# Other places in the common order for the transposes, evictions, weights, products with V and the mean-square chain of an attention and soft-MoE layer on eight cores

## The chip, the cores and the metric

The kernel runs on the 8 cores of one Trainium2 chip. Each core computes one element of a batch of 8 (512 tokens of width 256), with all weights; the cores exchange nothing. A core has TensorE (PE, matrix products, and PEld for its weight loads), VectorE (DVE), ScalarE (ACT), GpSimd (POOL) and SyncE (SP, which here only issues DMAs). The metric is the device time of the slowest core in microseconds (us).

## The reference, cut to what matters

```
Q, K, V = X @ Wq.T, X @ Wk.T, X @ Wv.T              # 16 heads; Q and K of two branches of 16, V of 32
A1, A2 = causal scores of branch 1 and 2, scaled
attn = softmax(A1) - lam * softmax(A2)              # per head, 512 x 512
O = attn @ V
O = O / sqrt(mean(O*O) + eps) * rms_scale * 0.2     # per head
x = layernorm(X + O.concat @ Wo.T)
xn, sn = rmsnorm(x), rmsnorm(slot_embeds)           # 8 experts of 128 slots
logits = xn @ sn.T
slots = softmax(logits over tokens).T @ xn
eo = gelu(slots @ w1 + b1) @ w2 + b2                # per expert
out = layernorm(x + softmax(logits over slots) @ eo)
```

## The kernel before

A core goes through two parts. The first is attention, about 150 us; the second is the soft mixture of experts, which the change doesn't touch.

Attention is cut into 16 heads in 4 groups (`hg`) of 4. The causal scores of a head, 4 query tiles of two branches, are cut into 5 **units** that each fill one PSUM bank (`S_UNITS`): unit 0 and 1 are query tile 3 of either branch (512 columns), 2 and 3 are 384 + 128 columns, and 4 is query tile 1 of both branches (256 + 256). There are four such banks.

Every engine walks through one and the same list, `ORDER`, and executes those steps of it that are its own. So the list is the program order of every engine at once, and semaphores do the rest. `attention_order()` makes the list. Its steps, by the names that the text uses, with the lines of the kernel before:

- **S(h, u)**: PE computes the scores of unit u of head h (L533) and adds the mask (L543). It waits until the bank is free, that is for the exponentials four units earlier. S runs 3 units ahead of E in the list.
- **E(h, u)**: DVE takes the row extremes (L994; L990 for unit 4), ACT computes the exponentials with them as bias (L773) into `prob` and sums the rows.
- **CR, CW, CD(h)**: when all five units are done, DVE inverts the second branch's row sums (L1004), makes `weight` (L1009), and multiplies the second branch's probabilities of query tiles 3 and 2 by it (L1015). POOL multiplies those of tiles 0 and 1 (L873); it waits for `weight` alone.
- **T(h, u)**, u = 0, 1, 2: PE transposes and sums both branches in 8, 8 and 4 products (L558), into two banks in turn. T(h, 0) waits for the multiplications of both engines, and each T for the eviction two transposes earlier: T(h, 0) for TE(h-1, 1), T(h, 1) for TE(h-1, 2), T(h, 2) for TE(h, 0).
- **TE(h, u)** copies a transposed unit from PSUM to `attn_t`. Units 0 and 2 are ACT's (L781), unit 1 is DVE's (L1000).
- **PW, PV(hg, j)**: the products with V of a group of four heads (L579), in the order j = 0, 1, 3, 2 of key tiles. PW is the first half of j = 0.
- **OC, OS, MS, MR, RW, RT, RX(hg)**: the mean-square chain of a group. DVE copies O out of PSUM (L1019), ACT squares it (L787), PE takes the means (L591), DVE adds eps (L1024), POOL takes the power -1/2 (L903), DVE spreads it over 512 columns (`inv_wide`, L1038), PE transposes it (L598), DVE multiplies (L1043).
- **Q0 to QK, QH, QL**: projection of the queries and keys of groups 2 and 3 on PE (L506), the copy on ACT (L756) and the remainder on DVE (L950, L953), which SP stores to DRAM and loads again as `q_stack` and `k_stack`. **NH, NL**: POOL splits the slot matrix (L892, L894).

A place in the list is written as h.u, "in the slot after E(h, u)". S of the unit three further on stands ahead of E(h, u). After E(15, 4) a written-out list ends the attention; it is the same before and after.

Of the kernel before, what the change touches and what calls it, by code (L numbers as in the profile page):

```python
# [27 lines left out]
H, DH, DV = 16, 16, 32  # L28
E, S, HID = 8, 128, 1024
HD = H * DV  # L30
P = 128
NT, DC, HG, HC = N // P, D // P, HD // P, HID // P
GH = H // HG
# [17 lines left out]
NU = len(S_UNITS)  # L51
S_BANKS, S_AHEAD = 4, 3
# [11 lines left out]
PV_ORDER = (0, 1, 3, 2)  # L64
# [3 lines left out]
SN_PIECES = 4  # L68
# [6 lines left out]
N_LOADS = 2 * sum(len(x) for x in STACK_PARTS)  # L75


def attention_order():

    first, second = ([(kind, hg, b) for b in range(2) for kind in ("Q0", "Q1", "Q2", "QK", "QH", "QL")] for hg in range(2))  # L90
    order = first + [("SS", 0, 0)] + second + [(kind, j, 0) for j in range(NT) for kind in ("V", "VE")]
    order += [("NS", 0, 0)] + [(kind, n // 2, n % 2) for n in range(SN_PIECES) for kind in ("SN", "SE")]
    slots = {}

    def at(h, u, *step):
        slots.setdefault((h + u // NU, u % NU), []).append(step)

    for h in range(H):
        for u, (make, take) in enumerate(((10, 12), (11, 13), (13, 14))):
            at(h + make // NU, make % NU, "T", h, u)  # L100
            at(h + take // NU, take % NU, "TE", h, u)
        at(h + 1, 1, "CR", h, 0)
        at(h + 1, 2, "CW", h, 0)
        at(h + 1, 4, "CD", h, 0)
    at(0, 2, "LD", 0, 0)
    at(0, 4, "LA", 0, 0)
    for n in range(SN_PIECES):
        at(H // 2 + 2 * n, 3, "NH", n, 0)
        at(H // 2 + 2 * n + 1, 3, "NL", n, 0)
    for hg in range(2, HG):  # L110
        for b in range(2):
            for kind, u in (("Q0", 1), ("Q1", 2), ("Q2", 3), ("QK", 4), ("QH", 5), ("QL", 6)):
                at(2 * hg - 3 + b, u, kind, hg, b)
    for hg in range(HG - 2):

        for k, j in enumerate(PV_ORDER):
            if k == 0:
                at(GH * hg + 6 + k, 0, "PW", hg, j)
            at(GH * hg + 6 + k, 3 if k == 0 else 0, "PV", hg, j)
        h = GH * hg + 6 + NT - 1  # L120
        for step, u in (("OC", 3), ("OS", 4), ("MS", 7), ("MR", 9), ("RW", 12), ("RT", 13), ("RX", 14)):
            at(h + u // NU, u % NU, step, hg, 0)

    for k, j in enumerate(PV_ORDER):
        if k == 0:
            at(H - 2, 0, "PW", HG - 2, j)
        at(H - 2 + k // 2, 1 + k % 2 * 2, "PV", HG - 2, j)

    scores = [("S", h, u) for h in range(H) for u in range(NU)]
    order += scores[:S_AHEAD]  # L130
    for n, (_, h, u) in enumerate(scores):
        order += scores[n + S_AHEAD:n + S_AHEAD + 1] + [("E", h, u)] + slots.pop((h, u), [])

    a, b, p, q = H - 2, H - 1, HG - 2, HG - 1
    assert set(step for steps in slots.values() for step in steps) == {
        (kind, h, u) for h in (a, b) for u in range(NTU) for kind in ("T", "TE")} | {
        (kind, b, 0) for kind in ("CR", "CW", "CD")}
    return order + [
        ("WR", 0, 0), ("WR", 1, 0), ("CR", b, 0), ("T", a, 0), ("CW", b, 0), ("T", a, 1), ("OC", p, 0), ("TE", a, 0),
        ("CD", b, 0), ("TE", a, 1), ("T", a, 2), ("TE", a, 2), ("OS", p, 0), ("WR", 2, 0), ("T", b, 0), ("MS", p, 0),  # L140
        ("MR", p, 0), ("T", b, 1), ("TE", b, 0), ("TE", b, 1), ("T", b, 2), ("PW", q, 0), ("PV", q, 0), ("TE", b, 2),
        ("SQ", 0, 0), ("PV", q, 1), ("PV", q, 3), ("PV", q, 2), ("WR", 3, 0), ("WO", 0, 0), ("OC", q, 0), ("OS", q, 0),
        ("RW", p, 0), ("MS", q, 0), ("RT", p, 0), ("MR", q, 0), ("WO", 0, 1), ("RX", p, 0), ("RW", q, 0), ("RT", q, 0),
        ("WO", 1, 0), ("WO", 1, 1), ("RX", q, 0), ("WO", p, 0), ("WO", p, 1), ("WO", q, 0), ("WO", q, 1)]


ORDER = attention_order()
MISC = [x for x in ORDER if x[0] in ("QK", "V", "SN", "MS", "RT")]

# [1061 lines left out]
```

How the kernel before makes its waits and increments, by code:

```python
            @block.sync  # L428
# [5 lines left out]
                def load_stack(hg, b):  # L434
                    n = 2 * hg + b
                    sp.wait_ge(stage_out[n % 2], 32 * (n // 2 + 1))
                    if hg >= 2:
                        sp.wait_ge(scores_ready, s_seq(GH * (hg - 1) - 1, NU - 1) + 1)
                    else:
                        sp.wait_ge(stacks_zero[b], hg + 1)
                    view = qk_scr[hg, b].rearrange("h m r n -> m r h n")
                    for m in range(2):
                        for k, parts in STACK_PARTS[b]:
                            rows = slice(64 * m + DH * k, 64 * m + DH * (k + parts.stop - parts.start))
                            stack = (q_stack[hg % 2][rows, m], k_stack[hg % 2][rows])[b]
                            sp.dma_start(stack.bitcast(F32), view[m, DH * parts.start:DH * parts.stop])\
                                .then_inc(stack_in[hg % 2], 16)
                for kind, a, b in ORDER:
                    if kind != "QL":
                        continue
                    n = 2 * a + b
                    for part, made in enumerate((qk_hi, staged)):
                        sp.wait_ge(made, n + 1)
                        sp.dma_start(qk_scr[a, b].rearrange("h m (l r) n -> l (h m) r n", l=2)[part],
                                     stage[n % 2][:, part, :].bitcast(F32)).then_inc(stage_out[n % 2], 16)
                    if b == 1:
# [11 lines left out]
                sp.wait_ge(scores_ready, NU * H)
                for e in range(W_EARLY, E):
```

## Time and profile before

| | |
|---|---|
| median of 3 runs | 269.29 us (269.16 to 269.3) |
| the profiled execution, device time | 269.57 us |
| its span on the slowest core (core 5), first to last instruction | 267.8 us |
| the spans of the 8 cores | 264.1 to 267.8 us |
| mean granted TensorE clock of core 5 | 0.947 |
| busy share of the span | PE 85%, DVE 73%, ACT 59%, POOL 28% |

The profile is of one execution, and of core 5 where nothing else is said. In the timeline a row is one or several instructions of one engine: start and busy time in us, engine, line, operation, what it writes and reads with shapes, and in square brackets how long the engine had been idle ahead of it and who ended the wait. TensorE's instructions overlap, so that the time one costs is better read from the starts of two neighbours than from its own duration.

### The profile page before, as it was taken

How to read it: one execution, taken by the hardware profiler on the slowest of the kernel's cores; microseconds unless marked ns; L12 is line 12 of the kernel's file. 1: busy time of each engine (PE TensorE's matmuls, PEld its weight loads, DVE VectorE, ACT ScalarE, POOL GpSimd, SP SyncE). 2: the span in 40 equal slices, each digit the busy share in tenths (PEclk: the TensorE clock that was granted, in tenths of full speed). 3: DMA queues.
4: the chain of work that ended last, by engine and by line, in shares of the span. 5: the costliest groups of instructions: out<-in, count | busy, mean ns of one | idle time of the engine just before them, and what ended most of it. 6: DMA issues, size and time to landing. Idle time of an engine off the chain costs nothing.

```text
span 267.8 us, 4390 instructions; the slowest of 8 cores (264.1 to 267.8 us)
## 1 busy us (share of the span) xinstructions
PE 226.6 (85%) x1560; PEld 182.6 (68%) x1560; DVE 196.8 (73%) x410; ACT 158.1 (59%) x446; POOL 73.8 (28%) x97
## 2 busy tenths in 40 slices
PE   0896488995989887987999877998999799999990
PEld 0752256773766666665678665777999799899990
DVE  2164468882687888899784457785799999999955
ACT  1103367782798878787875214784856399795100
POOL 5018001110122323842265128000000029094003
PEclk9998956998699999999999997999999999999996
DMA  6979779996950930000049950000049798000002
GB/s 171 306 225 187 126 202 156 315 346 196 169 173 7 175 61 2 1 1 2 0 143 310 306 188 1 0 0 2 0 130 302 214 308 296 11 0 0 2 1 78
DMA packets 10966, 34.27 MB, mean 128 GB/s; under 512 B 1600, under 2 KB 2624, under 8 KB 8640
## 3 DMA queue, kind: packets, MB, share of 16 engines
q1 hardware_dynamic: 10080, 31.17, 43.7%
q10 hardware_dynamic: 864, 2.82, 3.2%
q8 instruction: 12, 0.20, 0.3%
q14 instruction: 10, 0.08, 0.1%
HBM read 29.26 MB, written 4.72 MB: 127 GB/s over the span
## 4 chain that ended last, share of the span: by engine, by line
PE 39%; DVE 30%; DMA 15%; ACT 10%; issue 3%; POOL 2%; SPq 0%; POOLq 0%; DVEq 0%; ACTq 0%
DMA qk_scr<-stage 9%; PE psum L558 8%; ACT prob L773 6%; DVE w_lo L1120 5%; PE psum L533 4%; PE psum L506 4%; DMA k_stack<-qk_scr 3%; PE psum L579 3%; DVE h_hi L1112 3%; DVE max_run L1124 3%; DVE h_lo L1113 2%; DMA x_t<-in_x_t 2%; DVE neg_max L994 2%; DVE logits L1143 2%; PE psum L614 2%
## 5 line engine op out<-in xcount | busy, mean ns | idle before, releaser
L773 ACT ACTIVATE prob<-psum,neg_max 128x512 f32<-128x512 f32 (+3 forms) x128 | 66.6, 538 | 19.3 <-DVE neg_max L994 12.9
L533 PE MATMUL psum<-k_stack,q_stack 128*128 128x512 f32 (+3 forms) x128 | 42.3, 405 | 14.8 <-ACT prob L773 12.6
L994 DVE TENSOR_REDUCE neg_max<-psum 128x1 f32<-128x384 f32 (+1 forms) x96 | 44.1, 500 | 6.3 <-PE psum L543 5.5
L558 PE MATMUL psum<-ident,prob 128*128 128x128 f32 x320 | 43.2, 276 | 0.0
L533 PEld LDWEIGHTS psum<-k_stack,q_stack 128*128 128x128 f32 x128 | 23.0, 208 | 27.9 <-ACT prob L773 22.8
L873 POOL TENSOR_TENSOR prob<-prob,weight 128x128 f32<-128x128 f32 (+1 forms) x32 | 15.9, 517 | 79.5 <-DVE weight L1009 79.5
L558 PEld LDWEIGHTS psum<-ident,prob 128*128 128x128 f32 x320 | 36.2, 143 | 0.8 <-issue 0.4
L689 PE MATMUL psum<-slots_t,w 128*128 128x128 f32 x256 | 30.0, 275 | 0.9 <-ACT slots_t L817 0.9
L689 PEld LDWEIGHTS psum<-slots_t,w 128*128 128x128 f32 x256 | 29.3, 192 | 1.2 <-issue 1.1
L773 ACT ACTIVATION_READ_ACCUMULATOR prob<-psum,neg_max 128x1 f32 x128 | 27.5, 215 | 0.0
L506 PE MATMUL psum<-x_t,w_qk 128*128 128x256 f32 x64 | 21.0, 456 | 7.4 <-DMA x_t<-in_x_t 7.4
L543 PE MATMUL psum<-mask_b,ident_b 128*128 128x256 bf16 (+1 forms) x80 | 22.5, 281 | 0.0
L845 ACT ACTIVATE w_hi<-w 128x1024 fp32r<-128x1024 f32 x16 | 16.1, 1058 | 9.6 <-PE psum L702 7.4
L1120 DVE TENSOR_TENSOR w_lo<-w,w_hi 128x1024 fp32r<-128x1024 f32 x16 | 21.4, 1380 | 0.2 <-ACT w_hi L845 0.2
L827 ACT ACTIVATE h_sb<-psum,b_sb 128x128 f32<-128x128 f32 x64 | 17.9, 374 | 5.5 <-PE psum L689 5.5
L700 PE MATMUL psum<-w_hi,h_hi 128*128 128x256 f32 x64 | 18.8, 293 | 0.7 <-DVE h_lo L1113 0.6
L506 PEld LDWEIGHTS psum<-x_t,w_qk 128*128 128x128 f32 x64 | 13.4, 235 | 8.6 <-DMA x_t<-in_x_t 7.4
L781 ACT ACTIVATE attn_t<-psum 128x512 f32<-128x512 f32 (+1 forms) x33 | 16.5, 502 | 3.3 <-PE psum L558 3.3
L701 PE MATMUL psum<-w_lo,h_hi 128*128 128x256 f32 x64 | 18.1, 283 | 0.0
L702 PE MATMUL psum<-w_hi,h_lo 128*128 128x256 f32 x64 | 18.1, 282 | 0.0
L756 ACT ACTIVATE stage<-psum 128x512 fp32r<-128x512 f32 x8 | 4.8, 604 | 22.1 <-DMA qk_scr<-stage 13.2
L1000 DVE COPY attn_t<-psum 128x512 f32<-128x512 f32 x15 | 10.3, 686 | 9.4 <-PE psum L558 9.4
(139 smaller groups left out, 461.1 us busy)
## 6 DMA issues: line engine op xcount, KB each, us to landing
w<-in_w SPq DMA_DIRECT2D x16, 1024.0 KB, 9.2
qk_scr<-stage SPq DMA_DIRECT2D x16, 256.0 KB
q_stack<-qk_scr SPq DMA_DIRECT2D x8, 256.0 KB, 5.6
k_stack<-qk_scr SPq DMA_DIRECT2D x8, 256.0 KB, 7.0
slot_raw<-in_slot ACTq DMA_DIRECT2D x1, 1024.0 KB, 12.1
q_stack<-qk_scr SPq DMA_DIRECT2D x8, 128.0 KB, 4.6
k_stack<-qk_scr SPq DMA_DIRECT2D x8, 128.0 KB, 7.5
b_sb<-in_b SPq DMA_DIRECT2D x1, 1024.0 KB, 12.3
```

What stands on the lines that cost most here:

```text
L506: last = mm(misc_bank(n)[:, cols], w_qk[:, a, b, c, :], x_t[:, c, cols], start=c == 0, stop=c == DC - 1)
L533: mm(s_bank(n)[:, col:col + KEYS[qt]], q_stack[hg % 2][:, branch, a % GH, P * qt:P * qt + P], k_stack[hg % 2][:, a % GH, 0:KEYS[qt]], star ...
L543: mm(out, ident_b[:], mask_b[:, 0:blocks, :], start=False, stop=True, skip_group_check=True)\
L558: last = mm(t_bank(n)[:, col + P * (qt - j):col + P * (qt - j) + P], prob[a % P_SLOTS][:, branch, P_COL[qt] + P * j:P_COL[qt] + P * j + P] ...
L689: last = mm(h_bank(n)[:, S * q:S * q + S], w1_sb[k][:, c, P * hc:P * hc + P], slots_t[:, c, S * e:S * e + S], start=c == 0, stop=c == DC - 1)
L700: mm(eo_bank(e), hi, w2_hi[e % 2][:, hc, :], start=hc == 0, stop=False)
L701: mm(eo_bank(e), hi, w2_lo[k][:, hc, :], start=False, stop=False)
L702: last = mm(eo_bank(e), lo, w2_hi[e % 2][:, hc, :], start=False, stop=hc == HC - 1)
L773: last = ac(prob[a % P_SLOTS][:, branch, P_COL[qt]:P_COL[qt] + KEYS[qt]], s_bank(n)[:, col:col + KEYS[qt]], ACT.Exp, scale=-1.0, bias=neg_ ...
L827: last = ac(h_sb[e % 2][:, hc, :], h_bank(n)[:, S * q:S * q + S], ACT.Gelu, bias=b1_sb[:, e, hc:hc + 1])
L994: last = v.tensor_reduce(neg_max[:, a, branch, qt:qt + 1], s_bank(n)[:, col:col + KEYS[qt]], AX.X, ALU.min)
L1120: v.tensor_tensor(w2_lo[e % W_SLOTS][:, 4 * k:4 * k + 4, :], w2, w2_hi[e % 2][:, 4 * k:4 * k + 4, :].bitcast(F32), ALU.subtract).then_inc( ...
```

## The change

The places in the list are no longer worked out by `at(...)`. Four tables give them as numbers: a head's steps in units of the list from the head's first unit, a group's steps from the group's first head. What stands at n to n + 1 goes behind E number n, in the order of the numbers. The steps themselves, their instructions, buffers and semaphores are the same, and so are S, E and the list after E(15, 4).

```diff
+HEAD_STEPS = (("CR", 0, 6.0), ("CW", 0, 8.5), ("CD", 0, 9.1), ("T", 0, 10.7), ("TE", 0, 11.2), ("T", 1, 11.4),
+              ("T", 2, 13.1), ("TE", 1, 14.3), ("TE", 2, 14.8))
+GROUP_STEPS = (("PW", 0, 29.8), ("PV", 0, 33.2), ("PV", 1, 37.5), ("PV", 3, 42.1), ("PV", 2, 44.5), ("OC", 0, 47.4),
+               ("OS", 0, 49.3), ("MS", 0, 50.1), ("MR", 0, 52.2), ("RW", 0, 55.9), ("RT", 0, 56.9), ("RX", 0, 59.4))
+LATE_PV = (("PW", 0, 67.1), ("PV", 0, 69.5), ("PV", 1, 72.7), ("PV", 3, 73.4), ("PV", 2, 73.5))
...
-    for h in range(H):
-        for u, (make, take) in enumerate(((10, 12), (11, 13), (13, 14))):
-            at(h + make // NU, make % NU, "T", h, u)
-            at(h + take // NU, take % NU, "TE", h, u)
-        at(h + 1, 1, "CR", h, 0)
-        at(h + 1, 2, "CW", h, 0)
-        at(h + 1, 4, "CD", h, 0)
...
-            at(GH * hg + 6 + k, 3 if k == 0 else 0, "PV", hg, j)
-        h = GH * hg + 6 + NT - 1
-        for step, u in (("OC", 3), ("OS", 4), ("MS", 7), ("MR", 9), ("RW", 12), ("RT", 13), ("RX", 14)):
-            at(h + u // NU, u % NU, step, hg, 0)
...
+    steps += [(NU * h + at, (kind, h, b)) for h in range(H) for kind, b, at in HEAD_STEPS]
+    steps += [(NU * GH * hg + at, (kind, hg, b)) for hg in range(HG - 2) for kind, b, at in GROUP_STEPS]
...
-        order += scores[n + S_AHEAD:n + S_AHEAD + 1] + [("E", h, u)] + slots.pop((h, u), [])
+        order += scores[n + S_AHEAD:n + S_AHEAD + 1] + [("E", h, u)] + [step for at, step in steps if n <= at < n + 1]
```

Seen from head h, whose units are being scored: CW(h-1) goes from slot h.2 to h.3, TE(h-2, 0) from h.2 to h.1, and TE(h-2, 1) from h.3 to h.4, behind CD(h-1). T, CR, CD and TE(h-2, 2) keep their places among S and E. PV of j = 1 and 3 goes from slot .0 to .2 of its head, PV of j = 2 from .0 to .4 of the head before, PW from .0 to .4 of the head before. OC, MS, MR, RW and RT come one or two slots earlier. The last PVs of group 2 come up to five slots earlier (15.1 and 15.3 to 14.3).

DVE, in heads 10 and 11. `attn_t_100` is TE(8, 1), `prob_97` is head 9's, so L1015 is CD(9); the line numbers of the changed kernel are 26 lower. Before:

```order
L1009 SCALAR_TENSOR_TENSOR weight_64<-row_sum,neg_lam,inv_sum_63 128x4
L994 TENSOR_REDUCE neg_max<-psum 128x1 x2
L1000 COPY attn_t_100<-psum 128x512
L990 TENSOR_REDUCE neg_max<-psum 128x2
L1015 TENSOR_SCALAR prob_97<-prob_97,weight_64 128x512
L1015 TENSOR_SCALAR prob_97<-prob_97,weight_64 128x384
L1024 TENSOR_TENSOR mean_sq<-psum,eps_sum 128x16
L994 TENSOR_REDUCE neg_max<-psum 128x1 x2
L1004 RECIPROCAL inv_sum_63<-row_sum 128x4
L994 TENSOR_REDUCE neg_max<-psum 128x1 x2
L1009 SCALAR_TENSOR_TENSOR weight_64<-row_sum,neg_lam,inv_sum_63 128x4
L1038 COPY inv_wide<-inv_rms 128x512
```

And now:

```order
L998 TENSOR_TENSOR mean_sq<-psum,eps_sum 128x16
L968 TENSOR_REDUCE neg_max<-psum 128x1 x2
L983 SCALAR_TENSOR_TENSOR weight_64<-row_sum,neg_lam,inv_sum_63 128x4
L964 TENSOR_REDUCE neg_max<-psum 128x2
L989 TENSOR_SCALAR prob_97<-prob_97,weight_64 128x512
L989 TENSOR_SCALAR prob_97<-prob_97,weight_64 128x384
L974 COPY attn_t_100<-psum 128x512
L968 TENSOR_REDUCE neg_max<-psum 128x1
L1012 COPY inv_wide<-inv_rms 128x512
L968 TENSOR_REDUCE neg_max<-psum 128x1
```

The copy `attn_t_100` stood ahead of the reduction of unit 4 and now stands behind it and behind both multiplications; `weight` stands behind the reductions of unit 3; `mean_sq` is made before unit 3 of head 10, and `inv_wide` after unit 0 of head 11.

ACT, in head 11. `prob_99` is head 11's, `attn_t_101` is TE(9, 0) and TE(9, 2). Before:

```order
L773 ACTIVATE prob_99,row_sum<-psum,neg_max 128x512 x2
L773 ACTIVATE prob_99,row_sum<-psum,neg_max 128x384
L773 ACTIVATE prob_99,row_sum<-psum,neg_max 128x128
L781 ACTIVATE attn_t_101<-psum 128x512
L773 ACTIVATE prob_99,row_sum<-psum,neg_max 128x384
```

And now:

```order
L747 ACTIVATE prob_99,row_sum<-psum,neg_max 128x512 x2
L755 ACTIVATE attn_t_101<-psum 128x512
L747 ACTIVATE prob_99,row_sum<-psum,neg_max 128x384
L747 ACTIVATE prob_99,row_sum<-psum,neg_max 128x128
L747 ACTIVATE prob_99,row_sum<-psum,neg_max 128x384
```

The eviction of transposed unit 0 moved from behind the exponentials of unit 2 to ahead of them.

POOL, around the power of group 0. `prob_97` is CD(9), `prob_98` is CD(10). Before:

```order
L892 CAST sn_hi<-sn_t 128x512
L873 TENSOR_TENSOR prob_97<-prob_97,weight_64 128x128
L873 TENSOR_TENSOR prob_97<-prob_97,weight_64 128x256
L899 TENSOR_SCALAR w_o<-w_o,rms_col 128x1024
L903 TENSOR_TENSOR inv_rms<-mean_sq,powers 128x16
L894 TENSOR_TENSOR sn_lo<-sn_t,sn_hi 128x512
L873 TENSOR_TENSOR prob_98<-prob_98,weight_64 128x128
```

And now:

```order
L873 TENSOR_SCALAR w_o<-w_o,rms_col 128x1024
L877 TENSOR_TENSOR inv_rms<-mean_sq,powers 128x16
L866 CAST sn_hi<-sn_t 128x512
L847 TENSOR_TENSOR prob_97<-prob_97,weight_64 128x128
L847 TENSOR_TENSOR prob_97<-prob_97,weight_64 128x256
L868 TENSOR_TENSOR sn_lo<-sn_t,sn_hi 128x512
```

The power and the cast now stand ahead of POOL's share of CD(9), behind which they stood.

## Rows read from the trace of the kernel before

**Rows 1.** Chain that ended last, heads 8 and 9: start, us, what.

```profile
87.85 0.61 DVE neg_max L990
88.48 1.03 ACT prob L773 x4
89.56 0.50 PE psum L533 x2
90.18 0.87 PE psum L558 x8
91.41 0.43 PE psum L533 x2
91.97 0.89 PE psum L558 x8
92.88 0.69 DVE attn_t L1000
```

**Rows 2.** Timeline of ACT, head 6.

```profile
77.27 0.42 ACT L781 ACTIVATE attn_t<-psum 128x256 f32<-128x256 f32 x1
...
80.80 0.45 ACT L773 ACTIVATE prob<-psum,neg_max 128x128 f32<-128x128 f32 x1
...
82.33 0.48 ACT L773 ACTIVATE prob<-psum,neg_max 128x256 f32<-128x256 f32 x1 [0.99 <-DVE neg_max L990]
...
83.24 0.38 ACT L781 ACTIVATE attn_t<-psum 128x256 f32<-128x256 f32 x1
```

**Rows 3.** Timeline of DVE, heads 8 and 9.

```profile
93.49 0.68 DVE L990 TENSOR_REDUCE neg_max<-psum 128x2 f32<-128x512 f32 x1
94.08 0.81 DVE L1015 TENSOR_SCALAR prob<-prob,weight 128x512 f32<-128x512 f32 x2
...
96.86 0.75 DVE L994 TENSOR_REDUCE neg_max<-psum 128x1 f32<-128x384 f32 x2
98.82 0.69 DVE L1000 COPY attn_t<-psum 128x512 f32<-128x512 f32 x1 [1.21 <-PE psum L558]
99.43 0.68 DVE L1019 COPY o_sb<-psum 128x512 f32<-128x512 f32 x1
```

**Rows 4.** Timeline of PE, heads 10 and 11, and the means (L591).

```profile
105.46 1.01 PE L591 MATMUL psum<-head_mean,o_sq 128*128 128x4 f32 x8
...
107.82 0.51 PE L533 MATMUL psum<-k_stack,q_stack 128*128 128x384 f32 x2
...
109.62 0.85 PE L579 MATMUL psum<-attn_t,v_sb 128*32 128x384 f32 x8
110.40 0.50 PE L533 MATMUL psum<-k_stack,q_stack 128*128 128x256 f32 x2
...
112.85 0.60 PE L598 MATMUL psum<-ident,inv_wide 128*128 128x128 f32 x4
```

**Rows 5.** Stretches: us, busy time and count of each engine, PEclk, DMA share, GB/s.

```profile
76.00:131.00 55.00, 47.85 (x400) 35.08 (x398) 45.41 (x113) 46.01 (x165) 19.87 (x31) 1.00 0.20 46
```

**Rows 6.** Timeline of POOL and of DVE around the powers, ACT behind them.

```profile
107.59 2.94 POOL L903 TENSOR_TENSOR inv_rms<-mean_sq,powers 128x16 f32<-128x16 f32 x1 [1.77 <-DVEq L1028]
110.50 1.28 POOL L894 TENSOR_TENSOR sn_lo<-sn_t,sn_hi 128x512 fp32r<-128x512 f32 x1
...
109.53 0.21 DVE L1009 SCALAR_TENSOR_TENSOR weight<-row_sum,neg_lam,inv_sum 128x4 f32<-128x4 f32 x1
110.57 1.50 DVE L1038 COPY inv_wide<-inv_rms 128x512 f32<-128x512 f32 x1 [0.82 <-POOL inv_rms L903]
...
152.42 0.43 DVE L1038 COPY inv_wide<-inv_rms 128x512 f32<-128x512 f32 x1
...
112.77 0.58 ACT L773 ACTIVATE prob<-psum,neg_max 128x384 f32<-128x384 f32 x1 [1.53 <-DVE neg_max L994]
```

**Rows 7.** Timeline of ACT: head 4, unit 4 of heads 5 and 15.

```profile
64.24 0.60 ACT L756 ACTIVATE stage<-psum 128x512 fp32r<-128x512 f32 x1 [4.04 <-DMA qk_scr<-stage]
...
76.37 0.49 ACT L773 ACTIVATE prob<-psum,neg_max 128x256 f32<-128x256 f32 x1
...
139.42 0.47 ACT L773 ACTIVATE prob<-psum,neg_max 128x256 f32<-128x256 f32 x1 [0.17 <-DVE neg_max L990]
```

More of the change, by code:

```diff
@@ L75 @@
 N_LOADS = 2 * sum(len(x) for x in STACK_PARTS)
+HEAD_STEPS = (("CR", 0, 6.0), ("CW", 0, 8.5), ("CD", 0, 9.1), ("T", 0, 10.7), ("TE", 0, 11.2), ("T", 1, 11.4),
+              ("T", 2, 13.1), ("TE", 1, 14.3), ("TE", 2, 14.8))
+GROUP_STEPS = (("PW", 0, 29.8), ("PV", 0, 33.2), ("PV", 1, 37.5), ("PV", 3, 42.1), ("PV", 2, 44.5), ("OC", 0, 47.4),
+               ("OS", 0, 49.3), ("MS", 0, 50.1), ("MR", 0, 52.2), ("RW", 0, 55.9), ("RT", 0, 56.9), ("RX", 0, 59.4))
+QK_STEPS = (("Q0", 0.3), ("Q1", 1.3), ("Q2", 2.3), ("QK", 3.3), ("QH", 4.3), ("QL", 5.3))
+QK_FROM = {(2, 0): 6, (2, 1): 11, (3, 0): 16, (3, 1): 21}
+OTHER_STEPS = (("LD", 0, 0, 2.5), ("LA", 0, 0, 4.5))
+LATE_PV = (("PW", 0, 67.1), ("PV", 0, 69.5), ("PV", 1, 72.7), ("PV", 3, 73.4), ("PV", 2, 73.5))
 def attention_order():
@@ L92, in attention_order @@
     order += [("NS", 0, 0)] + [(kind, n // 2, n % 2) for n in range(SN_PIECES) for kind in ("SN", "SE")]
-    slots = {}
-    def at(h, u, *step):
-        slots.setdefault((h + u // NU, u % NU), []).append(step)
-    for h in range(H):
-        for u, (make, take) in enumerate(((10, 12), (11, 13), (13, 14))):
-            at(h + make // NU, make % NU, "T", h, u)
-            at(h + take // NU, take % NU, "TE", h, u)
-        at(h + 1, 1, "CR", h, 0)
-        at(h + 1, 2, "CW", h, 0)
-        at(h + 1, 4, "CD", h, 0)
[L105 to L118, printed above, removed]
-            at(GH * hg + 6 + k, 3 if k == 0 else 0, "PV", hg, j)
-        h = GH * hg + 6 + NT - 1
-        for step, u in (("OC", 3), ("OS", 4), ("MS", 7), ("MR", 9), ("RW", 12), ("RT", 13), ("RX", 14)):
-            at(h + u // NU, u % NU, step, hg, 0)
[L124 to L127, printed above, removed]
+    steps = [(at, (kind, a, b)) for kind, a, b, at in OTHER_STEPS]
+    steps += [(NU * (H // 2 + 2 * n + k) + 3.4, (kind, n, 0)) for n in range(SN_PIECES) for k, kind in enumerate(("NH", "NL"))]
+    steps += [(NU * h + at, (kind, h, b)) for h in range(H) for kind, b, at in HEAD_STEPS]
+    steps += [(first + at, (kind, hg, b)) for (hg, b), first in QK_FROM.items() for kind, at in QK_STEPS]
+    steps += [(NU * GH * hg + at, (kind, hg, b)) for hg in range(HG - 2) for kind, b, at in GROUP_STEPS]
+    steps += [(at, (kind, HG - 2, b)) for kind, b, at in LATE_PV]
+    steps.sort(key=lambda x: x[0])
     scores = [("S", h, u) for h in range(H) for u in range(NU)]
@@ L131, in attention_order @@
     for n, (_, h, u) in enumerate(scores):
-        order += scores[n + S_AHEAD:n + S_AHEAD + 1] + [("E", h, u)] + slots.pop((h, u), [])
+        order += scores[n + S_AHEAD:n + S_AHEAD + 1] + [("E", h, u)] + [step for at, step in steps if n <= at < n + 1]
     a, b, p, q = H - 2, H - 1, HG - 2, HG - 1
-    assert set(step for steps in slots.values() for step in steps) == {
+    assert set(step for at, step in steps if at >= NU * H) == {
         (kind, h, u) for h in (a, b) for u in range(NTU) for kind in ("T", "TE")} | {
```

## The prediction

> **What bounds the kernel now.** I read the chain that ended last first. From the mid-60s to 131 us it repeats one ring, once a head [rows 1]: DVE's reduction of unit 4, ACT's exponentials of unit 4, PE's scores of unit 3 of the next head, the transposes T0, the scores of unit 4, the transposes T1, DVE's eviction of T1 (TE1), and again the reduction of unit 4. From one reduction at 87.85 to the end of the eviction at 93.57 that is 5.72 us, 0.36 of them a product with V that lies between T0 and the scores of unit 4 (from 91.05 to 91.41). The ring closes only because TE1 stands ahead of the reduction of unit 4 in DVE's order. The reader is to see that TE1 has nothing to do with unit 4: the data don't need the ring, the order does.
>
> The timelines say the same from the engines' side: ACT waits 0.99 us ahead of unit 4 for DVE [rows 2], DVE waits 1.21 us ahead of TE1 for PE [rows 3]. In the stretch 76 to 131 no engine is full: PE 47.9 of 55 us, ACT 46.0, DVE 45.4 [rows 5]. From unit 4 of head 5 to unit 4 of head 15 ACT needs 139.42 - 76.37 = 63.05 us, 6.3 a head [rows 7].
>
> Ahead of that, at 64.24, ACT is released by a store to DRAM after 4.04 us without work [rows 7]. What the change saves ahead of it is lost there; heads 0 to 3 are worth nothing.
>
> **What each engine needs for a head.** Without waits:
> - ACT: from one eviction of T2 at 77.27 to the end of unit 3 at 81.25, and from 82.33 to 83.24 for unit 4 [rows 2]: 4.9 us at most.
> - DVE: 93.49 to 97.61 (five units, weight, both multiplications) and 0.61 for TE1, which is 98.82 to 99.43 [rows 3]: 4.7 us. The mean-square chain adds per group two passes of 0.6 (OC, RX), a small one, and `inv_wide` at 0.43 to 1.50 [rows 3, 6]: up to 0.7 a head.
> - PE: from 107.82 to 112.85 with a product with V of 0.78 (109.62 to 110.40) in it [rows 4]: 4.25 us bare. The five products with V of a group have 1280 columns, at 0.78 for 384 some 2.6 us, 0.65 a head: 4.9. Means and transposes of the chain add 1.0 + 0.6 a group [rows 4]: 5.3.
>
> So the best is 4.9 a head in group 1, and 5.3 to 5.4 where the chain runs, against 6.3 now.
>
> **The change, part by part.**
> TE1 behind unit 4 and CD: the reduction of unit 4 then waits for its own scores alone. The ring falls to the two that are left. One is ACT's: end of unit 4's exponentials, scores of unit 3 (89.56 to 90.18, 0.62), T0 (0.87), TE0, then units 2, 3 and 4, that is 0.1 to start + 0.62 + 0.87 + 3.3 (a TE0 of 0.5, two units of 0.95 and one of 0.91 [rows 2]) = 4.9. The other is DVE's: unit 4 (0.59), multiplications (0.8), TE1 (0.6), the next T0 (0.9) which needs that bank, scores of unit 4 (0.5): 3.4 [rows 1, 3]. Neither is over ACT's own work, so TE1's late place costs nothing; the cover is the 1.5 us by which the second is shorter.
>
> TE0 one unit earlier on ACT: after unit 1 ACT comes to it at 0.3 + 0.67 + 0.67 = 1.6 us behind unit 4, and T0 is ready at 0.1 + 0.62 + 0.87 = 1.6. It is even; a product with V in front of T0 would turn it into a wait, and the change takes it out of there. At head 5 TE0 fills a wait that ACT has anyway: 0.47 us saved once.
>
> CW one or two units later: POOL's multiplication (about 1 us) ends some 2.5 us behind the exponentials of unit 4, T0 of that head is wanted 3 us later. Nothing, but POOL now works when DVE multiplies: bounded by 0 and 1.07 a head, since a DVE copy that met a POOL instruction took 1.50 instead of 0.43 [rows 6]. I take 0.1, as DVE has 0.2 to 0.5 us a head to spare and meets it seldom while it waits for the scores of unit 4.
>
> The products with V: same work. From between T0 and the scores of unit 4 (on the ring) to places where PE waits for a bank.
>
> The chain: now `inv_wide` waits 0.82 us for the power, takes 1.50 and then holds back unit 3, for which ACT waits 1.53 [rows 6]. Then: the means stand ahead of T(8, 0), which PE reaches about 0.9 us later, so head 10 costs 4.9 + 0.5 (square) + 0.4 = 5.8. The power starts two slots earlier and ends about when DVE gets to `inv_wide`, behind unit 0 of head 11. The copy is behind POOL's cast and multiplication then, so I keep 1.50 and not 0.43; unit 1 is late by 0.8: head 11 costs 5.8, head 12 with RX 5.3.
>
> **The sum.** Unit 4 of head 5 at 75.9 (76.37 - 0.47). Head 6: 5.1, since DVE lags there. Heads 7 to 9: 5.05 each (PE with its products). Heads 10, 11, 12, 13: 5.8, 5.8, 5.3, 5.05. Head 14 has the means and three products with V: 5.9; head 15 `inv_wide`, its transposes and the wait for T0 behind them: 6.0. Together 54.1, so unit 4 of head 15 begins at 130.0 instead of 139.42: 9.4 us. Three engines at 90 to 100% don't interlock without losses; 0.1 us for each of ten heads takes 1.0 off: 8.4. What follows, the written-out list and the experts, is PE's and DVE's own work behind that and moves as a whole; the expert weights are requested after the last scores and move with them. 269.57 - 8.4 = 261.2 for the profiled execution. That one is 0.3 above the median of the runs, so 260.9 there.
>
> Ends: all heads at their busiest engine (4 x 4.9 + 6 x 5.4 = 52.0) gives 11.5 us, 257.8. POOL meeting DVE's multiplication in every head for 1.07 less the 0.3 to spare, 0.8 instead of the 0.1 assumed, would take back 7 us in ten heads; in the four of group 1, where DVE has more to spare, about half: some 5, so 266.
>
> **Rivals.**
> 1. The power blocks DVE. DVE's CD(9) and CD(13) now fall into the 2.94 us of a power, which they did not: the mean is ready two units earlier, CD comes 1.4 us later, so up to 1.5 us of blocking each. For it: the copy at 110.57 began 0.07 after POOL's subtraction and took 1.50. Against it: `weight` at 109.53, with two operands in SBUF, ran inside the power in 0.21 [rows 6]. If so, two times 1.5 less what is to spare: 2.4 us, 263.3. The Trainium skill, SBUF — State Buffer, section "Who interferes with whom", says that GpSimd holds the port pair that it shares with VectorE for its whole instruction, and that `tensor_scalar` in its two-port mode and instructions with two SBUF inputs are blocked fully. By that rule this rival is certain; the trace agrees for the copy and disagrees for `weight`.
> 2. Balance. PE, DVE and ACT get into each other's way more than 0.1 a head, and POOL meets DVE: 5.7 a head on average, 57 us: 5 to 5.5 us saved, 264.2.
> 3. Nothing gained: the wait only moves. T(h, 0) now waits for both multiplications and TE1 behind them; if a head's TE0 on ACT had to wait for that each time, by the 1.4 that the ring lost, all stays at 6.3: 269.3. Against it is the 1.5 us of cover above.
> 4. Slower: the second ring (3.4) with something new in it. TE1 is behind DVE's multiplication; were that blocked in every head, the next T0, the scores and unit 4 behind it would be late. It decides from 6.3 - 3.4 = 2.9 us more; a meeting with POOL costs 1.07, only the power (2.94) is of that size, and it comes twice. With 0.1 above it in each head: 270.3.
>
> **How the numbers follow.** The forecast 0.60 (258.5 to 262.5), rival 1 0.15, rival 2 0.15, rival 3 0.03, rival 4 0.03, and 0.04 for a larger gain. The first three and the last are faster by far more than 0.2%, which is about what a measurement here can tell from no change: faster 0.94, within 0.2% 0.03, slower 0.03. The range reaches over rivals 1 and 2: 258.3 to 265.0.
>
> **What would show it.** TE1 should no more be waited for by a reduction; ACT's wait ahead of unit 4 (0.99) should be gone and its idle time between 76 and 130 fall to 3 us or less; heads 6 to 9 at 5.0 to 5.1; `inv_wide` still near 1.5; CD(9) at 0.8, or over 2 for rival 1; unit 4 of head 15 near 131 on core 5, and the 118 us behind the end of attention as before. A POOL multiplication that T0 waits for, or a slower clock of PE in a new pause, would make it wrong.

## The result, and the profile after

The changed kernel takes 261.18 us (median of 5 runs, 260.48 to 269.96), the kernel before, on the same chip, 269.3 us. The ratio is 0.9692, with a 95% interval from 0.9661 to 0.9723: 8.3 us less by the ratio, 8.4 were forecast. (The ratio leaves out runs in which the cores of a die were granted a lower clock.) The profiled execution took 260.48 us, its cores 256.3 to 258.7 us, against 264.1 to 267.8.

The first view is the chain that ended last, in heads 6 and 7 and then 9 to 11 of core 5; it answers to [rows 1]. Columns: start, us, what.

```profile
78.23 0.60 DVE neg_max L964
78.83 1.06 DVE prob L989 x2
79.89 0.60 DVE attn_t L974
80.49 1.20 DVE neg_max L968 x2
81.77 1.30 DVE neg_max L968 x4
83.07 0.13 DVE weight L983
83.20 0.60 DVE neg_max L964
83.81 1.42 DVE prob L989 x2
...
94.78 1.61 DVE prob L989 x2
...
103.03 1.04 POOL prob L847 x2
104.07 0.14 issue
104.21 1.06 PE psum L532 x8
```

The ring through DVE, ACT and PE is gone. From 75.5 to 99 nearly the whole chain is one engine: DVE does unit 4, its multiplications, TE1, units 0 to 3, the weight, and unit 4 again, with hardly a pause. From 104.2 on it is PE in the same way, until the end of attention. So the bound is no longer a loop of waits but first DVE's and then PE's own work.

The stretch 76 to 131, which answers to [rows 5]:

```profile
76.00:131.00 55.00, 53.59 (x466) 41.25 (x465) 53.62 (x128) 50.60 (x180) 25.89 (x35) 1.00 0.20 44
```

PE rose from 47.9 to 53.6 of 55 us, DVE from 45.4 to 53.6, ACT from 46.0 to 50.6. ACT's timeline, which answers to [rows 2]:

```profile
79.48 0.40 ACT L747 ACTIVATE prob<-psum,neg_max 128x128 f32<-128x128 f32 x1
79.82 0.51 ACT L747 ACTIVATE prob<-psum,neg_max 128x256 f32<-128x256 f32 x1
80.27 0.52 ACT L747 ACTIVATE prob<-psum,neg_max 128x256 f32<-128x256 f32 x1
...
86.51 0.69 ACT L747 ACTIVATE prob<-psum,neg_max 128x512 f32<-128x512 f32 x1 [0.35 <-DVE neg_max L968]
```

Unit 4 follows unit 3 at once; the 0.99 us are gone. What ACT still waits for is unit 0, behind DVE's longer multiplications.

DVE and POOL, which answer to [rows 3] and [rows 6]:

```profile
78.75 1.14 DVE L989 TENSOR_SCALAR prob<-prob,weight 128x512 f32<-128x512 f32 x2
94.70 2.01 DVE L989 TENSOR_SCALAR prob<-prob,weight 128x512 f32<-128x512 f32 x2
100.85 0.80 DVE L989 TENSOR_SCALAR prob<-prob,weight 128x512 f32<-128x512 f32 x2
102.77 0.47 DVE L1012 COPY inv_wide<-inv_rms 128x512 f32<-128x512 f32 x1
```

```profile
78.31 0.97 POOL L847 TENSOR_TENSOR prob<-prob,weight 128x128 f32<-128x128 f32 x2 [4.00 <-DVE weight L983]
95.32 1.17 POOL L873 TENSOR_SCALAR w_o<-w_o,rms_col 128x1024 f32<-128x1024 f32 x1
99.44 2.94 POOL L877 TENSOR_TENSOR inv_rms<-mean_sq,powers 128x16 f32<-128x16 f32 x1 [2.95 <-DVEq L1002]
103.03 1.03 POOL L847 TENSOR_TENSOR prob<-prob,weight 128x128 f32<-128x128 f32 x2
```

DVE's pair of multiplications takes 1.14 us where POOL's runs beside it, 2.01 where POOL's multiplication and then `w_o` do, and 0.80 inside POOL's power. `inv_wide` takes 0.47 instead of 1.50.

PE and ACT behind that, in head 11, and unit 4 of heads 5 and 15 with what follows, which answer to [rows 4] and [rows 7]:

```profile
104.21 1.06 PE L532 MATMUL psum<-ident,prob 128*128 128x128 f32 x8 [0.82 <-POOL prob L847]
105.31 0.60 ACT L755 ACTIVATE attn_t<-psum 128x512 f32<-128x512 f32 x1 [0.66 <-PE psum L532]
73.17 0.68 DVE L964 TENSOR_REDUCE neg_max<-psum 128x2 f32<-128x512 f32 x1
128.28 0.69 DVE L964 TENSOR_REDUCE neg_max<-psum 128x2 f32<-128x512 f32 x1
129.82 1.03 PE L580 MATMUL psum<-x_res,ident 128*128 128x256 f32 x4
148.15 0.43 DVE L1034 BATCH_NORM_STATS2 stat<-psum 128x6 f32<-128x256 f32 x1 [3.20 <-PE psum L588]
```

From DVE's unit 4 of head 5 to that of head 15 is 128.28 - 73.17 = 55.11 us. This **stretch of ten heads** serves as the measure below. It leaves out the wait for the DRAM store, which differs by some us between cores and executions, and it repeats: before it is 63.32 to 63.36 on seven cores (64.91 on core 1, median 63.35), after 55.11 to 55.14 on all eight, and 55.09 to 55.14 when the changed kernel ran again.

Core 1 of before shows why the median is taken. Its head 6 took 7.82 us instead of 6.25, its other nine heads 57.09 together, as on the other cores. The columns of these stretches are those of [rows 5], and PEclk, the granted TensorE clock in parts of full speed, stands behind the brackets:

```profile
76.00:77.00 1.00, 1.00 (x7) 0.95 (x7) 1.00 (x6) 1.00 (x3) 0.00 (x0) 0.50 0.53 205
78.00:79.00 1.00, 1.00 (x9) 0.20 (x8) 0.00 (x0) 0.94 (x4) 0.11 (x1) 0.50 0.50 193
```

From 76 to nearly 80 us TensorE was granted half speed, its level of 1.2 GHz, after three waits for ACT of 1.07, 0.25 and 0.29 us; core 0 had the same three and kept its clock. In six of the runs below, one to three cores are longer in the same way, by 1.0 to 1.6 us.

### The profile page after: what moved, and what is told of

Same layout as the page of the kernel before. It is cut to its first block, busy times and chain, and to the rows that moved or that the text cites. A ratio compares the mean times of both kernels' runs of the same rounds, so it can differ in the third digit from the quotient of the medians.

```text
span 258.7 us, 4390 instructions; the slowest of 8 cores (256.3 to 258.7 us)
## 1 busy us (share of the span) xinstructions
PE 222.5 (86%) x1560; PEld 182.3 (70%) x1560; DVE 198.0 (77%) x410; ACT 157.9 (61%) x446; POOL 74.7 (29%) x97
## 4 chain that ended last, share of the span: by engine, by line
DVE 37%; PE 37%; DMA 15%; ACT 5%; issue 4%; POOL 2%; SPq 0%; POOLq 0%; DVEq 0%; ACTq 0%
DMA qk_scr<-stage 9%; DVE neg_max L968 7%; PE psum L532 6%; DVE w_lo L1094 5%; PE psum L480 4%; PE psum L507 3%; DMA w_qk<-in_w_qk 3%; DVE h_hi L1086 3%; DVE max_run L1098 3%; DVE prob L989 3%; DMA k_stack<-qk_scr 3%; PE psum L553 3%; DVE h_lo L1087 3%; DVE logits L1117 2%; PE psum L588 2%
## 5 line engine op out<-in xcount | busy, mean ns | idle before, releaser
L747 ACT ACTIVATE prob<-psum,neg_max 128x512 f32<-128x512 f32 (+3 forms) x128 | 65.8, 538 | 9.9 <-DVE neg_max L968 9.4
L507 PE MATMUL psum<-k_stack,q_stack 128*128 128x512 f32 (+3 forms) x128 | 40.8, 387 | 8.3 <-ACT prob L747 7.0
L968 DVE TENSOR_REDUCE neg_max<-psum 128x1 f32<-128x384 f32 (+1 forms) x96 | 43.3, 498 | 5.9 <-PE psum L517 5.0
L532 PE MATMUL psum<-ident,prob 128*128 128x128 f32 x320 | 42.6, 274 | 0.8 <-POOL prob L847 0.8
L507 PEld LDWEIGHTS psum<-k_stack,q_stack 128*128 128x128 f32 x128 | 21.9, 197 | 19.9 <-ACT prob L747 14.0
L517 PE MATMUL psum<-mask_b,ident_b 128*128 128x256 bf16 (+1 forms) x80 | 21.4, 268 | 0.0
L989 DVE TENSOR_SCALAR prob<-prob,weight 128x512 f32<-128x512 f32 (+1 forms) x32 | 18.9, 629 | 0.0
```

Source lines behind the costliest of these rows:

```text
L507: mm(s_bank(n)[:, col:col + KEYS[qt]], q_stack[hg % 2][:, branch, a % GH, P * qt:P * qt + P], k_stack[hg % 2][:, a % GH, 0:KEYS[qt]], star ...
L517: mm(out, ident_b[:], mask_b[:, 0:blocks, :], start=False, stop=True, skip_group_check=True)\
L532: last = mm(t_bank(n)[:, col + P * (qt - j):col + P * (qt - j) + P], prob[a % P_SLOTS][:, branch, P_COL[qt] + P * j:P_COL[qt] + P * j + P] ...
L747: last = ac(prob[a % P_SLOTS][:, branch, P_COL[qt]:P_COL[qt] + KEYS[qt]], s_bank(n)[:, col:col + KEYS[qt]], ACT.Exp, scale=-1.0, bias=neg_ ...
L968: last = v.tensor_reduce(neg_max[:, a, branch, qt:qt + 1], s_bank(n)[:, col:col + KEYS[qt]], AX.X, ALU.min)
L989: last = v.tensor_scalar(p2, p2, weight2[:, a, qt:qt + 1], None, ALU.mult)
```

## The experiments

All are made with the tables of the changed kernel, which can also write out the order of before. The stretch is the median over the eight cores of the profiled execution.

| kernel | stretch, us | ratio of times to before (95% interval) |
|---|---|---|
| before | 63.35 | 1 |
| chain_only | 62.68 | 1.0006 (0.9988 to 1.0024) |
| pv_only | 60.25 | 0.9883 (0.9832 to 0.9934) |
| not_te1 | 59.39 | 0.987 (0.9766 to 0.9974) |
| only_group | 58.27 | none; one run, 264.98 us |
| only_te1 | 57.34 | 0.9824 (0.9709 to 0.9939) |
| cw_latest | 55.99 | 0.9766 (0.9725 to 0.9807) |
| te0_late | 55.19 | 0.9714 (0.9682 to 0.9746) |
| changed kernel | 55.12 | 0.9692 (0.9661 to 0.9723) |
| after_again (the same) | 55.12 | 0.9695 (0.966 to 0.973) |
| te1_and_group | 54.80 | 0.972 (0.9683 to 0.9757) |
| means_behind | 54.80 | none; one run, 261.38 us |
| cw_early, cw_early_5 | 53.55, 53.56 | 0.9651 (0.9564 to 0.9739), 0.9628 (0.9588 to 0.9669) |

**TE1 alone.** Order of before, with

```diff
-("TE", 1, 13.05), ("TE", 2, 14.0)
+("TE", 2, 14.8), ("TE", 1, 14.9)      # behind CD at 14.6
```

TE2 stays in its slot.

> The order of before with one move: DVE's eviction TE1 goes behind the reduction of unit 4 and behind both multiplications. Theory A (the ring through TE1 set the pace and its removal is the gain): the pace falls from 6.3 to about 5.4 us a head, 5.0 where no mean-square step lies in the way; 262.5 us. Theory B (the gain came mostly from taking the products with V and OC out of the ring): the products with V still delay the scores of unit 4, so 265 to 268.

Measured: 57.34 us, 6.0 less than before, and a ratio of 0.9824. Theory A's pace of 5.4 a head would be 54, so it explains most of the stretch, not all; the whole time (264.8 to 265.6 us) lies by the near edge of theory B's range and not at A's 262.5. What remains in the way are the products with V, which still delay the scores of unit 4, and `inv_wide`. Core 0, DVE, heads 7 and 11:

```profile
85.06 0.69 DVE L963 TENSOR_REDUCE neg_max<-psum 128x2 f32<-128x512 f32 x1 [0.95 <-PE psum L516]
85.67 0.81 DVE L988 TENSOR_SCALAR prob<-prob,weight 128x512 f32<-128x512 f32 x2
105.43 1.50 DVE L1011 COPY inv_wide<-inv_rms 128x512 f32<-128x512 f32 x1 [0.23 <-POOL inv_rms L876]
```

**All but TE1.** The changed kernel, with

```diff
-("TE", 1, 14.3)
+("TE", 1, 13.7)
```

> The changed kernel with TE1 put back between the reductions of unit 3 and unit 4. The ring is closed again, but nothing lies in it: 0.61 + 1.03 + 0.62 + 0.87 + 0.56 + 0.89 + 0.69 = 5.3 us a head from the rows of before. Theory A: slower than the changed kernel by 3 us or more, 264 and above. Theory B: the changed kernel ran at 5.5 a head, so a ring of 5.3 costs nothing, 261 within 1 us.

Measured: 59.39, so TE1's place is worth 4.3 us in the changed kernel; theory B in its strong form fell. Heads 6 to 8 ran at 5.2, as the ring of 5.3 said. From head 9 on they ran at 6.0 to 6.4. In head 8 DVE's pair met POOL's subtraction and took 1.86, and the chain of heads 9 and 10 also holds a product with V and the means; how much of the slowdown each of these makes is not shown. Core 2, DVE, head 8:

```profile
89.29 0.69 DVE L973 COPY attn_t<-psum 128x512 f32<-128x512 f32 x1 [0.45 <-PE psum L531]
90.50 1.86 DVE L988 TENSOR_SCALAR prob<-prob,weight 128x512 f32<-128x512 f32 x2
```

**The steps of a group alone, then its two halves.** Order of before with the changed kernel's GROUP_STEPS and LATE_PV; the halves take PW and PV, or OC to RX, from them.

> The order of before for the steps of a head, and the new places for the steps of a group alone (products with V, OC, OS, MS, MR, RW, RT). Theory A: the ring stays, little is gained, 267 to 269. Theory B: the ring without the products with V takes 5.3 to 5.4 us a head, most of the gain is here: 262 to 264.

> The order of before with the products with V (PW and PV) alone at their new places. In the ring they took 0.36 to 0.78 us a head. All steps of a group together took 58.27 for the stretch of ten heads (before 63.35). If the products with V are the larger part of it: 60.0. If the mean-square chain is: 62.

> The order of before with OC, OS, MS, MR, RW and RT alone at their new places. OC leaves the ring (0.6, twice), the wait for the power (0.82) and inv_wide (1.50 to about 0.45) go away or meet other work: 2 to 3 us of 63.35, so 61, if the chain's places count by themselves; no less than 63 if the ring hides them.

Measured: 58.27, 60.25 and 62.68. The products with V bring 3.1 us of 63.35 by leaving the ring, as their rows said; the chain's places 0.7 instead of the 2 to 3 expected, a little more than if the ring hid them (no less than 63), and nothing in the whole time. Together they bring 5.1, more than 3.1 + 0.7. In pv_only the ring shows bare; core 0, the chain that ended last:

```profile
78.20 0.69 DVE attn_t L973
78.90 0.61 DVE neg_max L963
...
79.53 1.03 ACT prob L746 x4
...
80.60 0.50 PE psum L506 x2
...
81.23 0.87 PE psum L531 x8
...
82.47 0.89 PE psum L531 x8
...
83.38 0.69 DVE attn_t L973
```

83.38 - 78.20 is 5.18 us a head, with nothing between T0 and the scores of unit 4. In chain_only `inv_wide` still stands at 1.39 on the chain, behind a multiplication of 1.29.

**TE0 back.** The changed kernel with `("TE", 0, 12.0)` for 11.2.

> The changed kernel with ACT's eviction TE0 back behind the exponentials of unit 2. From unit 4 of head 5 to unit 4 of head 15 before took 63.35 us and the changed kernel 55.12. Theory (DVE and PE set the pace, ACT has 0.5 us a head to spare): no difference, 55.1 within 0.5. Rival (TE0's place was worth what its row takes, 0.48, in each head that PE's T2 waits for): 57 to 60.

Measured: 55.19. TE0's new place is worth 0.07 us, nothing.

**CW earlier and later.** The changed kernel with `("CW", 0, 7.6)`, its old slot, or `("CW", 0, 9.05)`, behind unit 4, for 8.5.

> The changed kernel with the weights CW back in slot 2, ahead of the reductions of unit 3, so that POOL's multiplication (0.97 us) is over before DVE's begins. In the changed kernel DVE's pair took 1.06 to 1.61 us instead of 0.73 and DVE is on the path without a gap from 75 to 99. If that meeting costs what the rows say: the pair back at 0.8 in heads 5 to 8, 1 to 2.5 us less than the changed kernel, 259.5. Rival: PE is as full (4.9 of 5.3 us a head), nothing gained, 261.

> The changed kernel with the weights CW still later, behind the reduction of unit 4, so that POOL's multiplication (0.97 us) begins with DVE's. The dose to the run with CW early: there DVE's pair took 0.80 and the stretch 53.55, in the changed kernel 1.14 and 55.12. If the meeting costs DVE its overlap: pair 1.5 to 1.8, 0.4 to 0.6 us more in each of five to ten heads, 58 to 60. Rival (POOL gives way when DVE comes first, or PE hides it): 55 to 56.

Measured: 53.55, 55.12, 55.99 with CW early, as changed, and latest. DVE's pair takes 0.80, 1.14 and 1.41 us in heads 5 and 6. DVE of cw_early (core 0), then of cw_latest (core 0), then POOL of both:

```profile
77.30 0.80 DVE L988 TENSOR_SCALAR prob<-prob,weight 128x512 f32<-128x512 f32 x2
```

```profile
80.44 1.41 DVE L988 TENSOR_SCALAR prob<-prob,weight 128x512 f32<-128x512 f32 x2
```

```profile
76.19 0.97 POOL L846 TENSOR_TENSOR prob<-prob,weight 128x128 f32<-128x128 f32 x2 [3.67 <-DVE weight L982]
```

```profile
80.49 1.15 POOL L846 TENSOR_TENSOR prob<-prob,weight 128x128 f32<-128x128 f32 x2 [4.21 <-DVE weight L982]
```

POOL is done at 77.16 before DVE's pair begins at 77.30, or begins 0.05 us behind it. The dose is there and has the size of the rows at the early side. The 58 to 60 expected of the latest was too much, and its rival's 55 to 56 came true: POOL gives way as well (1.15 instead of 0.97), and in heads 8 and 12 the pair took only 0.96. With CW early DVE is no longer the bound: PE is busy 49.54 of 50 us between 76 and 126. So the ten pairs are 2.9 us shorter together than in the changed kernel, and the stretch is 1.57.

**TE1 and the group's steps, CW and TE0 as before.** Order of before with both.

> The order of before with two moves: TE1 behind unit 4 and CD, and the steps of a group at their new places; CW and TE0 stay as before. Alone the first took the stretch of ten heads from 63.35 to 57.34 us, the second to 58.27; they would add up to 52.3. Theory (they add up only down to what PE and DVE need, and CW's new place is a loss): as the changed kernel with CW early, 53.6, so about 1.5 us faster than the changed kernel. Rival (TE0 or CW in their new places matter once both are done): 55 or more.

Measured: 54.80, with a ratio of 0.972. The sum of the single gains would be 52.3, so they overlap, as expected. But it is 1.2 us over cw_early. The difference lies mostly in heads 10 and 14 (6.31 and 6.64 us against 5.93 and 5.91), with 0.26 in head 12. On core 1 there is a longer wait too, PE of head 11:

```profile
103.94 1.07 PE L531 MATMUL psum<-ident,prob 128*128 128x128 f32 x8 [1.19 <-POOL prob L846]
```

In cw_early_5, core 1, the same wait is

```profile
100.68 1.07 PE L531 MATMUL psum<-ident,prob 128*128 128x128 f32 x8 [0.22 <-POOL prob L846]
```

The two orders differ in TE0's place, in whether the means MS stand ahead of T(h, 0) or behind it, and in whether RX stands ahead of CD and TE1 or behind them. The last run moves the means alone: cw_early with `("MS", 0, 50.8)` for 50.1.

> The changed kernel with CW early and PE's means MS behind T(h, 0) instead of ahead of it. The order of before with TE1 and the group's steps moved took 54.79 for the stretch and had T(9, 0) wait 1.19 us for POOL, the changed kernel with CW early 53.55 and 0.22. Theory (the means behind T0 start the power later, POOL's multiplication stands behind the power, and T0 of the next head waits for it): 54.5 to 54.9 and a wait near 1.2. Rival (the difference came from TE0's place): 53.6 and 0.2.

Measured: 54.80, and on core 1, DVE of head 10 and PE of head 11,

```profile
99.54 0.17 DVE L997 TENSOR_TENSOR mean_sq<-psum,eps_sum 128x16 f32<-128x16 f32 x1 [0.82 <-PE psum L564]
104.62 1.06 PE L531 MATMUL psum<-ident,prob 128*128 128x128 f32 x8 [1.19 <-POOL prob L846]
```

So it is the means, but the wait of T(9, 0) is not where the time goes: it stands in head 11, and head 11 takes 5.63 us here and 5.62 in cw_early. The loss is in head 10 (6.67 against 5.93) and head 14 (6.63 against 5.91). In head 10 DVE waits 0.82 us for the means ahead of `mean_sq`, which it doesn't in cw_early, and the reductions of units 3 and 4 stand behind that in its order; in head 14 it waits 1.57 us, in cw_early 0.69. te1_and_group fits: 0.46 us in head 10, which is 0.38 longer than cw_early's, and 1.57 in head 14. The power too starts 0.9 us later, counted from unit 4 of head 9, POOL's multiplication of head 9 is queued behind it, and T(9, 0) waits for that; by then head 10 was late already. What TE0's and RX's places add in te1_and_group (0.26 us in head 12, 0.18 in head 6) is not shown apart. Of the chain's steps MS is the only one that was moved by itself.

**The better version again, beside the changed kernel.**

> The changed kernel with CW back ahead of the reductions of unit 3, once more and with more runs, beside the changed kernel on the same chip. The stretch was 53.55 against 55.12, so 0.5 to 0.6% under the changed kernel: a ratio to before of 0.963 to 0.966 where the changed kernel has 0.969. Rival: what is gained there is lost behind unit 4 of head 15, since PE has the same work left; the same ratio.

> The changed kernel itself, for the comparison on the same chip: ratio 0.969, stretch 55.12.

Measured: 0.9628 (0.9588 to 0.9669) and 0.9695 (0.966 to 0.973). The intervals still touch, but both comparisons and the stretch (1.6 us, 0.6%) go the same way: one number in the table, CW at 7.6 instead of 8.5, beats the kernel before and very likely the changed one. The rival is true in part: from unit 4 of head 15 to the last instruction the cores take 130.4 and 130.5 us with CW early (medians of two profiled executions), 130.0 and 129.5 in the changed kernel.

## Why the prediction was right, and where a term was off

**The mechanism** was right: the ring closed by TE1's place in DVE's order, with the products with V in it, set the pace. TE1's place is worth 6.0 us alone (only_te1) and 4.3 in company (not_te1); the products with V 3.1 alone. TE1's late place costs nothing: no transpose waited for it. Two readings were loose. The lines of [rows 1] start at unit 4 of head 7 and belong to heads 7 and 8. And the ring doesn't repeat once a head from the mid-60s to 131: it does from 77.5 to 106 and from 120 to 130, and in heads 11 and 12 the chain of before runs through the power and ACT:

```profile
107.59 2.95 POOL inv_rms L903
...
110.57 1.50 DVE inv_wide L1038
...
115.94 2.36 ACT prob L773 x8
```

**The sum** came out almost exactly, 54.1 + 1.0 forecast for ten heads and 55.1 measured, but from terms that were off to both sides, and that they cancelled is luck:
- DVE meeting POOL: taken as 0.1 us a head "as DVE meets it seldom". It met it in nearly every head of group 1, for 0.34 (1.14 against 0.80) to 1.2 us (2.01), because DVE did not wait for the scores of unit 4 any more. CW early gives 1.57 us of it back, and there the pair still meets `w_o` and takes 1.60. This made heads 8, 9 and 10 5.33, 5.65 and 6.15 instead of 5.15, 5.15 and 5.9, with the loss for interlocking included.
- With it fell the step "ACT's own work" as the floor of group 1: the chain shows DVE. ACT was idle for 4.4 of the 55 us between 76 and 131, where 3 or less was to be the sign.
- `inv_wide` was kept at 1.50 and took 0.47; head 11 was 5.42 instead of 5.9. In its place T(9, 0) waited 0.82 us for POOL, which the prediction named as something that would make it wrong and gave no price.
- TE0: 0.47 us saved once at head 5 was forecast; the run with TE0 back shows 0.07 in all. Head 5 took 6.42 us before and 6.65 after, on cores at full clock.
- The written-out list "moves as a whole": from unit 4 of head 15 to the statistics it took 157.5 - 138.7 = 18.8 us before and takes 148.15 - 128.28 = 19.9 now. PE still has T1, the chain's transposes and T2 of head 13 to do when it begins, 1.54 us behind unit 4 instead of some 0.5. One us of the 8.2 saved in the stretch is given back there.
- Heads 0 to 4 were to give nothing. Unit 4 of head 4 lay at 66.0 to 68.2 us on the cores before and at 64.4 to 66.5 after, but at 64.4 to 68.1 when the changed kernel ran again: the earlier start of the first execution is not the change's.

So the whole time agrees by luck too. The stretch gives 8.2 us and the written-out list takes 1.0 back, 7.2; the other 1.1 of the 8.3 lie ahead of head 6 and behind the statistics, where cores and executions differ by more than that, and no run here ties them to the change.

**The rivals.** Rival 1, the power blocks DVE: fell, the pair ran inside the power at 100.85 in 0.80. The Trainium skill, SBUF — State Buffer, "Who interferes with whom", gives the shared port pair to whichever of the two issues first, for its whole instruction, and blocks the other fully. The traces agree in the main for POOL's multiplication, cast and subtraction: the pair took 0.34 us more behind a multiplication that had 0.53 left, and beside a subtraction even `weight`, with two operands in SBUF, took 0.84 instead of 0.21 (cw_early, core 0, head 11). They disagree for the power: in its 2.94 us neither `weight` (0.21) nor the pair (0.80) was held up. Rival 2, balance: its mechanism was there and worth 1.6 us, not 3 to 4. Rivals 3 and 4 fell.

## What to carry to other kernels

Where several engines walk through one list, look in the chain for a ring that comes back each iteration, and ask of each arrow whether the data need it or only an engine's order; moving that one step gave 6.0 us here and taking foreign work out of the ring (0.4 to 0.8 us of products a head) 3.1, and together they give less than their sum, down to the fullest engine. Then look again at once: waits of the old bound had kept two engines off each other's SBUF port, and with the waits gone a step that was free to move (`weight`, one slot) costs 1.6 us in ten heads. A long operation of a slow engine (the power) held nobody up by itself in the changed kernel; what was queued behind it, and what stood behind the step that feeds it, came late. So what feeds it goes ahead of work that can wait.

## What the runs showed of the hardware

- A stretch of ten heads in which no engine waits for a DMA repeats to 0.05 us over cores and executions, where whole times scatter by several us, as long as the granted clock stays at 1.00 in heads 5 and 6. With the median of the cores it tells apart 0.1 us of an order, 0.04% of the time.
- A fall of the granted clock to 0.50 for nearly 4 us, behind three waits of TensorE (1.07, 0.25 and 0.29 us), cost core 1 of before 1.6 us in head 6. Core 0 with the same waits kept its clock; why the one fell and not the other is not shown.
- VectorE's multiplication pair and GpSimd's: apart 0.80 and 0.97; GpSimd 0.44 us ahead, 1.14 and 0.97; begun together, 1.41 and 1.15. Each is two instructions, and it is by instruction that they give way: begun together (cw_latest, head 6) POOL's first takes 0.40 as alone, DVE's first 0.73 instead of 0.47, POOL's second 0.79 instead of 0.61, DVE's second 0.76 instead of 0.41.
- GpSimd's power of 128 x 16 takes 2.94 us and does not hold up VectorE's multiplications, its copy out of PSUM or `weight` in that time.
